# GCN bias inside the product, tanh read from PSUM, new instruction lists, and the first x on ScalarE's queue

## The chip, the cores and the metric

The kernel runs on all eight cores of one Trainium2 chip. Each core computes 8 of the 64 graphs and holds a copy of all weights; the cores exchange nothing. The metric is the device time of one execution in microseconds, that of the slowest core. The kernel before takes 105.12 us as the median of 3 runs (104.62 to 105.87).

## The reference

The input x is 64 graphs of 128 nodes with 256 features, adj is 128 x 128 per graph, all fp32. Four graph layers follow one another; each is f(x, adj) + x and then a normalisation over the features (no gain, eps 1e-5):

- Layer 0: a hypergraph convolution with W1 (256 to 512), relu, layer norm, a second convolution with W2 (512 to 256), plus a residual.
- Layer 1: graph attention with W (256 x 256): scores, a masked softmax, a weighted sum, elu.
- Layer 2, the GCN, which the change touches: A is (adj != 0) with ones on its diagonal, deg the sum of its rows, dinv = deg^-0.5. The result is tanh(dinv_i * sum_j A_ij dinv_j (x W)_j + b), with a bias vector b of 256 numbers.
- Layer 3: an attention over sums, with Wqk and Wv.

## The kernel before

A core's 8 graphs are worked on in 4 groups g of 2 graphs (q). Nodes lie on the 128 partitions. Every engine has a list of steps written out by hand, `PE_ORDER`, `DVE_ORDER`, `ACT_ORDER` and `POOL_ORDER` (lines 7 to 41); `run` walks a list and issues each step's instructions, so an engine does its steps strictly in that order, and semaphores carry the dependences from engine to engine. SyncE (SP) issues all loads on its one queue, in the order of lines 307 to 326: the first half of adj, x of the first two graphs, W1, b1, x of the next two, gamma, W2, the second half of adj, and so on.

Each group owns two of the eight PSUM banks (2g and 2g+1); bank 6 is also the place of early weight products, bank 7 (`SPARE`) that of warming products and of `wa_product`.

The steps that matter here:

- Start: `warm` (TensorE multiplies ones while it waits for adj, L357), `mask_of`, `HT_of`, `B_inv`, `HTB_dve` and `weights_of` (DVE, from adj: L694, L654, L659, L664, L644), `S_product` (L405), `S_of` (ACT, L882), `D_inv` (DVE, L669 to L674), `D_rows` (L412), `D_row_copy` (ACT, L886), `px` (L428), `px_scaled` (DVE, L688), and then the first hidden products `ha:0`, `hb:0` (L352 on raw_w) and `ha:1` (L346).
- W2: `g_parts` (DVE, L600 and L603) sums the rows of W2 weighted by gamma, four instructions; `g_sum` (L364) multiplies it out; `W2_center` (L619) subtracts; `b_parts` (L600, L603) and `b_sum` (L370) do the like with beta. The second products `ya`, `yb` (L473, L476) need the centred W2.
- GpSimd (POOL): `AT_of` (L1037), `HTB_of` (L1032), `sq_sum` (L1055, L1057), `W2_low` (L1019), `xb_of` (L1050), `r_low_b` (L1023), `deg_rsqrt` (dinv by a power, L1044), and the small steps of each norm (`scale`: L1076 to L1083).
- GCN: `nx` (L538) multiplies x by A dinv, `nx_copy` (ACT, L898) copies, `agg` (L352 on raw_gcn) multiplies by the weights into PSUM, `agg_b` (DVE, L812) scales by dinv, adds the bias and writes V in SBUF, `tanh` (ACT, L973) works on V in place, `v2` (POOL, L1100) adds x, `v2_stat` (DVE, L725, L729) takes mean and variance, `scale2` (POOL) the root, `norm2` (DVE L744 and ACT L987, one graph each) applies them.
- Layer 3: `z` (L553), `x3T` (L504), `u` and `v` (L346 on wuv), `uz` (L823), `wrows` (L575), `w_max` (L829), `e_col` (L982), `p_sum` (L580), `p_of` (L833, L835), `v3` (L841), `norm3`, and the store.

A plain fp32 product of 256 columns shows as two MATMUL records in the trace, an f32r product as one. The split products (`W1`, `W2`, `WUV` as hi and lo parts) are f32r.

Of the kernel before, what the change touches and what calls it, by code (L numbers as in the profile page):

```python
# [1158 lines left out]
```

## Time and profile before

| | |
|---|---|
| median of 3 runs | 105.12 us (104.62 to 105.87) |
| the profiled execution's own time | 105.67 us |
| its span, slowest core (core 4) | 103.2 us |
| spans of the other cores | 99.7 to 101.6 us |
| busy: TensorE, DVE, ScalarE, GpSimd | 90.8, 75.1, 56.5, 55.9 us |

The span runs from the first to the last instruction of a core; the execution's time is 2.5 us longer. A share of busy time is an average over stages. The start of a matmul's record is when it was handed to the array, its end is modelled, so that consecutive products overlap in the records: the step from one start to the next is the cost of a product in a full stream.

### The profile page before, as it was taken

How to read it: one execution, taken by the hardware profiler on the slowest of the kernel's cores; microseconds unless marked ns; L12 is line 12 of the kernel's file. 1: busy time of each engine (PE TensorE's matmuls, PEld its weight loads, DVE VectorE, ACT ScalarE, POOL GpSimd, SP SyncE). 2: the span in 40 equal slices, each digit the busy share in tenths (PEclk: the TensorE clock that was granted, in tenths of full speed). 3: DMA queues.
4: the chain of work that ended last, by engine and by line, in shares of the span. 5: the costliest groups of instructions: out<-in, count | busy, mean ns of one | idle time of the engine just before them, and what ended most of it. 6: DMA issues, size and time to landing. Idle time of an engine off the chain costs nothing.

```text
span 103.2 us, 1896 instructions; the slowest of 8 cores (99.7 to 103.2 us)
## 1 busy us (share of the span) xinstructions
PE 90.8 (88%) x582; PEld 81.2 (79%) x582; DVE 75.1 (73%) x274; ACT 56.5 (55%) x142; POOL 55.9 (54%) x104
## 2 busy tenths in 40 slices
PE   5998982999999999899999999998899999999200
PEld 4788861989999999799896869887789889999200
DVE  1584709992477667972666979899689888999970
ACT  5016156008986761844939999995574763643020
POOL 2020000725959999999999622434979254134450
PEclk9999999999999999999999999999999999999965
DMA  2889998983000000000000000000000000004214
GB/s 79 122 211 111 238 267 141 190 287 100 0 0 0 0 0 10 0 0 0 0 10 0 0 0 0 3 0 0 0 0 0 6 0 0 0 6 102 102 61 142
DMA packets 5017, 5.64 MB, mean 55 GB/s; under 512 B 1168, under 2 KB 3728, under 8 KB 5008
## 3 DMA queue, kind: packets, MB, share of 16 engines
q1 hardware_dynamic: 5008, 5.52, 22.7%
q8 instruction: 5, 0.08, 0.3%
q14 instruction: 4, 0.03, 0.1%
HBM read 4.47 MB, written 1.05 MB: 54 GB/s over the span
## 4 chain that ended last, share of the span: by engine, by line
POOL 33%; DVE 19%; PE 12%; DMA 11%; ACT 10%; issue 7%; SPq 3%; POOLq 1%; DVEq 0%; ACTq 0%
DMA raw_w<-in_w_t 11%; POOL rstd L1080 6%; DVE bn L725 4%; POOL r_lo L1023 4%; POOL VY L1055 4%; POOL xb L1050 4%; PE ps L473 3%; PE ps L346 3%; POOL VY L1100 2%; DVE VY L841 2%; DVE X L744 2%; POOL vare L1076 2%; POOL dinv L1044 2%; ACT VY L973 2%; PE ps L389 2%
## 5 line engine op out<-in xcount | busy, mean ns | idle before, releaser
L987 ACT ACTIVATE X<-VY,nmr,rstd 128x256 f32<-128x256 f32 x15 | 9.0, 602 | 10.9 <-POOL nmr L1083 10.9
L1076 POOL TENSOR_TENSOR vare<-mv,eps 128x2 f32<-128x2 f32 x15 | 3.6, 237 | 16.6 <-DVE mv L729 16.6
L725 DVE BATCH_NORM_STATS2 bn<-VY 128x6 f32<-128x256 f32 x32 | 12.0, 414 | 0.4 <-POOL VY L1100 0.4
L1080 POOL TENSOR_TENSOR rstd<-vare,neg_half 128x2 f32<-128x2 f32 x15 | 10.5, 701 | 0.0
L922 ACT ACTIVATE r<-ps,b_sb 128x256 f32<-128x256 f32 x16 | 6.7, 473 | 6.7 <-PE ps L352 3.4
L744 DVE TENSOR_SCALAR X<-VY,mv,rstd 128x256 f32<-128x256 f32 x17 | 6.9, 407 | 3.7 <-POOL rstd L1080 3.0
L346 PE MATMUL ps<-wuv_hi,FT_hi 128*128 128x256 f32 x32 | 9.6, 299 | 0.0
L346 PE MATMUL ps<-wuv_hi,FT_lo 128*128 128x256 f32 x32 | 9.0, 281 | 0.0
L346 PE MATMUL ps<-wuv_lo,FT_hi 128*128 128x256 f32 x32 | 9.0, 281 | 0.0
L1032 POOL TENSOR_TENSOR HTB<-HT,Binv 128x256 f32<-128x256 f32 x2 | 1.2, 614 | 14.2 <-DVE Binv L659 14.2
L882 ACT ACTIVATE S<-ps 128x256 f32<-128x256 f32 x4 | 1.5, 384 | 12.8 <-PE ps L405 12.8
L352 PE MATMUL ps<-raw_gcn,FTP 128*128 128x256 f32 x32 | 7.8, 385 | 0.7 <-ACT FTP L898 0.7
L357 PE MATMUL ps<-ones 128*128 128x256 f32 x18 | 6.8, 535 | 1.2 <-DVE ones L590 1.2
L352 PE MATMUL ps<-raw_gat,FTP 128*128 128x258 f32 x32 | 7.6, 380 | 0.0
L346 PE MATMUL ps<-FT_hi,w_hi 128*128 128x256 f32 x24 | 7.6, 316 | 0.0
L476 PE MATMUL ps<-w_hi,r_hi 128*128 128x258 f32 x24 | 7.3, 303 | 0.0
L352 PEld LDWEIGHTS ps<-raw_gcn,FTP 128*128 128x128 f32 x32 | 5.8, 190 | 1.8 <-ACT FTP L898 1.1
L1100 POOL TENSOR_TENSOR VY<-VY,X 128x512 f32<-128x512 f32 x4 | 5.2, 1297 | 3.6 <-ACT VY L973 3.6
L476 PE MATMUL ps<-w_hi,r_lo 128*128 128x258 f32 x24 | 6.8, 283 | 0.0
L476 PE MATMUL ps<-w_lo,r_hi 128*128 128x258 f32 x24 | 6.8, 283 | 0.0
L346 PE MATMUL ps<-FT_lo,w_hi 128*128 128x256 f32 x24 | 6.8, 282 | 0.0
L346 PE MATMUL ps<-FT_hi,w_lo 128*128 128x256 f32 x24 | 6.7, 281 | 0.0
(144 smaller groups left out, 292.9 us busy)
## 6 DMA issues: line engine op xcount, KB each, us to landing
raw_w<-in_w_t SPq DMA_DIRECT2D x2, 512.0 KB, 9.3
out_x<-X SPq DMA_DIRECT2D x3, 256.0 KB, 2.6
adj_run<-in_adj_t SPq DMA_DIRECT2D x2, 256.0 KB, 7.3
X<-in_x SPq DMA_DIRECT2D x2, 256.0 KB, 7.8
X<-in_x SPq DMA_DIRECT2D x1, 512.0 KB, 9.9
raw_qk_t<-in_wqk_t SPq DMA_DIRECT2D x1, 512.0 KB, 8.7
raw_gat_t<-in_gat_w_t SPq DMA_DIRECT2D x1, 256.0 KB, 8.4
raw_gat<-in_gat_w SPq DMA_DIRECT2D x1, 256.0 KB, 8.9
```

What stands on the lines that cost most here:

```text
L346: last = mm(dst, left(s, k), right(w, k), start=k == 0 and n == 0, stop=k == KD - 1 and n == len(PARTS) - 1)
L352: last = mm(dst, left(k), right(k), start=k == 0, stop=k == KD - 1)
L357: mm(ps[:, SPARE, 0:D], ones[:, 0:N], ones[:], start=True, stop=True)
L476: last = mm(dst, R[s][:, g, k, q, :], W2[w][:, k, :], start=k == 0 and n == 0, stop=k == KH - 1 and n == len(PARTS) - 1)
L725: T.bn_stats(bn6[:, layer, g, q, :], V[:, g, q, :]).then_inc(s_bn[layer], 1)
L744: T.tensor_scalar(X[:, g, q, :], V[:, g, q, :], mv[:, layer, g, q, 0:1], rstd[:, layer, g, q:q + 1], ALU.subtract, ALU.mult).then_inc(s_xn ...
L922: last = A(r[:, g, m, :, :].rearrange("p q n -> p (q n)"), hidden_rows(g, m), ACT.Relu, bias=b1_sb[:, m:m + 1])
L987: A(X[:, g, q, :], V[:, g, q, :], ACT.Identity, scale=rstd[:, layer, g, q:q + 1], bias=nmr[:, layer, g, q:q + 1]).then_inc(s_xna[layer], 1)
L1023: P.tensor_tensor(R[1][:, g, back, :, :], r[:, g, back, :, :], R[0][:, g, back, :, :].bitcast(fp32), ALU.subtract).then_inc(s_rlo_b, 1)
L1076: P.tensor_tensor(vare[:, layer, g, :], mv[:, layer, g, :, 1], eps[:], ALU.add).then_inc(s_vare[layer], 1)
L1080: P.tensor_tensor(rstd[:, layer, g, :], vare[:, layer, g, :], neg_half[:, 0:G], ALU.pow).then_inc(s_rstd[layer], 1)
L1100: P.tensor_tensor(V[:, g, :, :], V[:, g, :, :], X[:, g, :, :], ALU.add).then_inc(s_v2, G)
```

## The change

The bias goes into the product. agg(g) issues after its two fp32 products a third one, f32r, over 24 rows: its left side holds sqrt(deg) of the graph's nodes (split in three rows that sum to it exactly enough), its right side the bias (split likewise), so that dinv times the PSUM result is the old sum plus b. `agg_b` and its eight DVE instructions are gone, and `tanh` reads PSUM directly with dinv as its scale, one instruction for a graph instead of one for a group. What the rows need is new: `degree_roots` (three small DVE instructions, after dinv), a transpose at the end of `wa_product` (which therefore waits for them), `roots` in `wa_cols` (one DVE instruction of 24 x 1024 from PSUM), and `bias_rows` (five small DVE instructions on 24 partitions). They lie in the R tiles of group 0, which nothing else uses.

The load of x of the first two graphs leaves SP's queue and is the first thing that ScalarE does, on its own queue. All four lists are written anew.

```diff
 PE_ORDER = """
-    warm:0 warm:1 warm:2 warm:3 warm:4 S_product:0 warm:5 warm:6 warm:7 D_rows:0 S_product:1 px:0 D_rows:1 warm:8
-    ha:0 px:1 hb:0 g_sum ha:1 ya:0 yb:0 S_product:2 b_sum hb:1 D_rows:2 S_product:3 ss:0 px:2 D_rows:3 qk_product
-    ha:2 wa_product hb:2 px:3 ya:1 py:0 ha:3 yb:1 ss:1 hb:3 ya:2 py:1 x1T:0 yb:2 ss:2 ya:3 x1T:1 wh:0 py:2 yb:3 ss:3
+    warm:0 warm:1 warm:2 warm:3 warm:4 S_product:0 warm:5 S_product:1 D_rows:0 px:0 warm:6 warm:7 D_rows:1 ha:0 px:1
+    hb:0 ha:1 g_sum hb:1 S_product:2 ya:0 b_sum yb:0 D_rows:2 S_product:3 ss:0 px:2 qk_product ha:2 py:0 D_rows:3
+    ya:1 hb:2 yb:1 ss:1 px:3 x1T:0 ya:2 wa_product py:1 yb:2 ss:2 ha:3 hb:3 wh:0 ya:3 py:2 x1T:1 yb:3 ss:3
...
-    agg:1 nx:2 agg:2 nx:3 z:0 x3T:0 agg:3 u:0 x3T:1 z:1 x3T:2 wrows:0 z:2 u:1 u:2 wrows:1 p_sum:0 v:0 p_sum:1
-    wrows:2 x3T:3 z:3 v:1 u:3 p_sum:2 v:2 wrows:3 v:3 p_sum:3
+    agg:1 nx:2 z:0 x3T:0 agg:2 nx:3 u:0 agg:3 wrows:0 x3T:1 z:1 v:0 u:1 x3T:2 p_sum:0 z:2 wrows:1 z:3 x3T:3 u:2
+    p_sum:1 v:1 u:3 wrows:2 v:2 p_sum:2 wrows:3 v:3 p_sum:3
...
 DVE_ORDER = """
-    const mask_of:0 HT_of:0 B_inv:0 HTB_dve:0 weights_of:0 HT_of:1 B_inv:1 HTB_dve:1 D_inv:0 D_inv:1 px_scaled
-    PT_first PT_of:1 W1_low g_parts px_low:1 HT_of:2 weights_of:1 B_inv:2 W2_center b_parts b2_halved HT_of:3
+    const HT_of:0 B_inv:0 weights_of:0 HTB_dve:0 HT_of:1 B_inv:1 HTB_dve:1 D_inv:0 D_inv:1 px_scaled mask_of:0
+    PT_first PT_of:1 W1_low px_low:1 g_parts HT_of:2 weights_of:1 HT_of:3 B_inv:2 W2_center b_parts B_inv:3 D_inv:2
...
 ACT_ORDER = """
...
-    score_of:3 h_exp:2 e_exp:3 norm1:1 wh_scaled:3 nx_copy:1 h_exp:3 norm1:2 tanh:0 nx_copy:2 tanh:1 norm1:3 norm2:0
...
+    nx_copy:0 score_of:3 h_exp:2 e_exp:3 norm1:1 tanh:0 wh_scaled:3 nx_copy:1 ATd_of:3 h_exp:3 norm1:2 norm2:0
...
 POOL_ORDER = """
-    identity AT_of:0 HTB_of:2 sq_sum:0 HTB_of:3 W2_low xb_of:0 h_rstd:0 sq_sum:1 deg_rsqrt xb_of:1 r_low_b:1
+    identity AT_of:0 AT_of:1 HTB_of:2 HTB_of:3 sq_sum:0 W2_low h_rstd:0 xb_of:0 r_low_b:1 sq_sum:1 scale0:0
...
-    h_rstd:3 UV_low scale0:3 scale1:0 scale1:1 scale1:2 v2:0 scale1:3 scale2:0 v2:1 v2:2 scale2:1 scale2:2 v2:3
+    h_rstd:3 UV_low scale0:3 scale1:0 scale1:1 v2:0 scale1:2 scale2:0 scale1:3 v2:1 v2:2 scale2:1 scale2:2 v2:3
...
-            sp.dma_start(flat_x[:, 0:G, :], x[:, 0:G, :]).then_inc(l_x[0], 16)
...
+                pe.wait_ge(s_roots, 3)
+                nc.tensor.transpose(ps[0:3 * NGRAPH, SPARE, ROOTS:ROOTS + N],
+                                    root_parts[:].rearrange("p j c -> p (j c)").bitcast(fp32), ident[:]).then_inc(s_wamm, 1)
...
             def agg(g):
+                pe.wait_ge(l_gcn, 16)
+                pe.wait_ge(s_bias, 5)
                 pe.wait_ge(s_fthi[2], done(g))
-                pe.wait_ge(l_gcn, 16)
-                for q in range(G):
-                    plain_product(graph_rows(g, q), lambda k: FTP[:, g, k, q, :],
-                                  lambda k: raw_gcn[:, k, :]).then_inc(s_agg, 1)
+                for q in range(G):
+                    for k in range(KD):
+                        mm(graph_rows(g, q), FTP[:, g, k, q, :], raw_gcn[:, k, :], start=k == 0, stop=False)
+                    mm(graph_rows(g, q), root_rows(g * G + q), bias_parts, start=False, stop=True).then_inc(s_agg, 1)
...
-            def agg_b(g):
-                dve.wait_ge(l_gcnb, 16)
-                dve.wait_ge(s_dinv, 1)
-                for q in range(G):
-                    dve.wait_ge(s_agg, each(g, q))
-                    T.scalar_tensor_tensor(V[:, g, q, :], graph_rows(g, q), dinv[:, g, q:q + 1], gcnb_row[:],
-                                           ALU.mult, ALU.add).then_inc(s_aggb, 1)
...
+            def x_first():
+                act.dma_start(X[:, 0, :, :], x[:, 0:G, :]).then_inc(l_x[0], 16)
...
             def tanh(g):
-                act.wait_ge(s_aggb, done(g, G))
-                A(V[:, g, :, :], V[:, g, :, :], ACT.Tanh).then_inc(s_th, G)
+                for q in range(G):
+                    act.wait_ge(s_agg, each(g, q))
+                    A(V[:, g, q, :], graph_rows(g, q), ACT.Tanh, scale=dinv[:, g, q:q + 1]).then_inc(s_th, 1)
```

## Rows read from the trace of the kernel before

**Rows 1.** The page: busy time, share of the span and instructions of each engine.
```profile
PE 90.8 (88%) x582; PEld 81.2 (79%) x582; DVE 75.1 (73%) x274; ACT 56.5 (55%) x142; POOL 55.9 (54%) x104
```

**Rows 2.** Spans and granted TensorE clock of three cores.
```profile
core 3: 101.6 us, clock 0.976
core 4: 103.2 us, clock 0.979
core 5: 99.7 us, clock 0.989
```

**Rows 3.** TensorE's waits, core 4: us in total, times, longest.
```profile
PE ps L364 <- DVE g_part L603: 2.3, 1, 2.3
PE ps L352 <- ACT FTP L898: 0.7, 1, 0.7
PE ps L498 <- DVE VY L769: 0.5, 2, 0.3
```

**Rows 4.** Stages of core 4: us; PE, PEld, DVE, ACT, POOL busy; clock, DMA, GB/s.
```profile
70.00:75.00 5.00, 4.31 (x27) 3.81 (x26) 4.11 (x16) 2.95 (x5) 3.54 (x10) 1.00 0.00 0
90.00:95.00 5.00, 5.00 (x45) 5.00 (x44) 4.97 (x19) 2.00 (x5) 2.26 (x8) 1.00 0.23 56
```

**Rows 5.** The start of core 4, in order of time: start us, us, instruction.
```profile
3.74 0.43 DVE L694 TENSOR_SCALAR negb<-adj_run 128x512 f32<-128x512 f32 x1 [2.40 <-DMA adj_run<-in_adj_t]
4.08 0.28 DVE L654 TENSOR_SCALAR_CACHE_REDUCE HT<-adj_run 128x128 f32<-128x128 f32 x1
...
10.56 1.92 PE L352 MATMUL ps<-FTP,raw_w 128*128 128x256 f32 x8
```

**Rows 6.** Core 4, from W2's landing to its first use.
```profile
15.41 0.35 DVE L600 TENSOR_SCALAR g_part<-raw_w,gamma_sb 128x256 f32<-128x256 f32 x1 [3.19 <-DMA raw_w<-in_w_t]
...
17.48 0.67 PE L364 MATMUL ps<-g_part,mean_sq 128*128 128x256 f32 x2 [2.35 <-DVE g_part L603]
```

**Rows 7.** Core 5, two lines: duration ns min/median/max, first and last start.
```profile
L364 PE MATMUL ps<-g_part,mean_sq x2: 379/379/379, 14.3 to 14.5; 128*128 128x256 f32 x2
L580 PE MATMUL ps<-ecol,ones x8: 165/210/251, 82.8 to 92.4; 128*128 128x2 f32 x8
```

**Rows 8.** A short stage of core 4 while the first loads arrive; columns as before.
```profile
2.00:2.50 0.50, 0.50 (x2) 0.41 (x2) 0.00 (x0) 0.22 (x2) 0.00 (x0) 1.00 0.79 279
```

**Rows 9.** Core 3: what TensorE waited for at its start.
```profile
PE ps L405 <- DVE HTB L644: 1.4, 1, 1.4
```

**Rows 10.** Core 4, groups by line: count, busy us, mean ns, idle before.
```profile
L812 DVE SCALAR_TENSOR_TENSOR VY<-ps,dinv,gcnb_row 128x256 f32<-128x256 f32 x8 | 3.5, 478 | 0.0
L973 ACT ACTIVATE VY<-VY 128x512 f32<-128x512 f32 x4 | 2.5, 623 | 0.4 <-DVE VY L812 0.4
L969 ACT ACTIVATE VY<-ps 128x256 f32<-128x256 f32 x8 | 2.9, 396 | 0.0
```

**Rows 11.** Core 4, neighbouring f32r products: one start to the next is the step.
```profile
83.80 0.28 PE L346 MATMUL ps<-wuv_hi,FT_hi 128*128 128x256 f32 x1
...
83.92 0.28 PE L346 MATMUL ps<-wuv_lo,FT_hi 128*128 128x256 f32 x1
```

**Rows 12.** Core 4, the GCN stage in order of time.
```profile
65.62 1.67 PE L352 MATMUL ps<-raw_gcn,FTP 128*128 128x256 f32 x7
...
70.58 0.61 ACT L973 ACTIVATE VY<-VY 128x512 f32<-128x512 f32 x1
...
70.82 1.05 PE L538 MATMUL ps<-ATd,X 128*128 128x128 f32 x8
71.33 1.27 POOL L1100 TENSOR_TENSOR VY<-VY,X 128x512 f32<-128x512 f32 x1 [1.30 <-ACT VY L973]
...
75.43 0.73 PEld L553 LDWEIGHTS ps<-X,adjTm 128*128 128x128 f32 x4 [0.18 <-issue]
```

**Rows 13.** Core 4, the end: the last product, and what follows it.
```profile
95.77 0.28 PE L580 MATMUL ps<-ecol,ones 128*128 128x2 f32 x2
...
96.57 0.14 DVE L833 RECIPROCAL prec<-ps 128x2 f32<-128x2 f32 x1
```

More of the change, by code:

```diff
@@ L25 @@
+    v1:2 v2_stat:0 norm1:2 v1_pos:3 norm2:0 v1:3 norm1:3 x3_low:0 v2_stat:1 v2_stat:2 uz:0 norm2:1 w_max:0 x3_low:1
+    norm2:2 v2_stat:3 norm2:3 uz:1 x3_low:2 p_of:0 w_max:1 v3:0 x3_low:3 p_of:1 uz:2 norm3:0 v3:1 w_max:2 uz:3
+    norm3:1 p_of:2 w_max:3 v3:2 p_of:3 v3:3 norm3:2 norm3:3
 """
 ACT_ORDER = """
-    table S_of:0 S_of:1 D_row_copy W1_high r_a:0 px_high:1 r_b:0 r_sq:0 S_of:2 W2_high beta_row r_a:1 S_of:3
-    adjTm_of:0 adjTm_of:1 h_mean2:0 px_high:2 r_b:1 uv_raw r_sq:1 adjTm_of:2 r_a:2 r_b:2 px_high:3 ATd_of:0 r_sq:2
@@ L34 @@
-    norm2:3 adjTm_of:3 x3_high:3 z_of:3 e_col:2 norm3:0 norm3:1 e_col:3 norm3:2
+    x_first table S_of:0 S_of:1 D_row_copy W1_high r_a:0 px_high:1 r_b:0 S_of:2 r_a:1 r_sq:0 r_b:1 beta_row W2_high
+    adjTm_of:0 S_of:3 h_mean2:0 adjTm_of:1 px_high:2 r_sq:1 r_a:2 uv_raw norm0:0 h_mean2:1 r_b:2 r_sq:2 px_high:3
+    ATd_of:0 ATd_of:1 x1_copy:0 ATd_of:2 r_a:3 h_mean2:2 r_b:3 UV_high wh_cols:0 norm0:1 r_sq:3 adjTm_of:2
+    adjTm_of:3 x1_copy:1 h_mean2:3 score_of:0 norm0:2 e_exp:0 x1_copy:2 wh_cols:1 wh_scaled:0 score_of:1 h_exp:0
@@ L35 @@
+    e_exp:1 norm0:3 wh_cols:2 wh_scaled:1 x1_copy:3 score_of:2 h_exp:1 e_exp:2 norm1:0 wh_cols:3 wh_scaled:2
+    nx_copy:0 score_of:3 h_exp:2 e_exp:3 norm1:1 tanh:0 wh_scaled:3 nx_copy:1 ATd_of:3 h_exp:3 norm1:2 norm2:0
+    nx_copy:2 z_of:0 tanh:1 x3_high:0 norm1:3 tanh:2 nx_copy:3 norm2:1 tanh:3 x3_high:1 norm2:2 z_of:1 e_col:0
+    norm2:3 x3_high:2 z_of:2 x3_high:3 e_col:1 z_of:3 norm3:0 e_col:2 norm3:1 e_col:3 norm3:2
 """
 POOL_ORDER = """
-    identity AT_of:0 HTB_of:2 sq_sum:0 HTB_of:3 W2_low xb_of:0 h_rstd:0 sq_sum:1 deg_rsqrt xb_of:1 r_low_b:1
@@ L210, in w_rows_of, with root_rows @@
             return rows_of(g, 1)[:, :, 0:N]
+        ROOTS = WA + 2 * KD
+        idle = [R[s][0:3 * NGRAPH, 0, :, :, :].rearrange("p k q n -> p (k q n)") for s in range(2)]
+        roots = idle[0].rearrange("p (j n) -> p j n", n=N)
+        bias_hi, bias_parts = idle[1][:, 0:D], idle[1][:, D:2 * D]
+        def root_rows(j):
+            return roots[:, j, :]
         def hidden_rows(g, m):
@@ L843, in v3 @@
                 statistics(3, g, s_v3)
-            run((const, g_parts, b_parts, W2_center, b2_halved, wa_cols, smask_cols, degrees, weights_of, W1_low, HT_of,
+            run((const, g_parts, b_parts, W2_center, b2_halved, wa_cols, degree_roots, bias_rows, smask_cols, degrees, weights_of, W1_low, HT_of,
                  B_inv, HTB_dve, D_inv,
                  PT_of, PT_first, px_scaled, mask_of, px_low, x3_low, r_high_a, r_high_b, r_low_a, norm0, norm1, norm2, norm3, h_var, y_of,
-                 v0, e_mask, e_rec, v1_pos, v1, agg_b, v2_stat, uz, w_max, p_of, v3), DVE_ORDER)
+                 v0, e_mask, e_rec, v1_pos, v1, v2_stat, uz, w_max, p_of, v3), DVE_ORDER)
         @block.scalar
@@ L1000, in norm3 @@
                 norm_apply(3, g)
-            run((table, W1_high, beta_row, W2_high, uv_raw, UV_high, S_of, D_row_copy, px_high, x1_copy, nx_copy, x3_high,
+            run((x_first, table, W1_high, beta_row, W2_high, uv_raw, UV_high, S_of, D_row_copy, px_high, x1_copy, nx_copy, x3_high,
                  ATd_of, adjTm_of, r_a, r_b, r_sq, h_mean2, wh_cols, score_of, e_exp, wh_scaled, h_exp, tanh, z_of,
```

66 lines of the change are left out of this document (44 added, 22 removed).

## The prediction

> **What bounds the kernel now.** I read the page's busy table first: TensorE is busy 90.8 us of 103.2 [rows 1]. Such a share is an average, so I read the stages next: in 90 to 95 us TensorE is busy without a break and DVE nearly so (4.97 of 5), while in 70 to 75 us TensorE has 0.7 us free [rows 4]. Then TensorE's waits: on core 4 it waited once for 2.3 us, for the last `g_parts` instruction, once for 0.7 us for `nx_copy`, and twice, 0.5 us together, for `y_of` [rows 3]. Little else interrupts it from the first hidden product (10.56 us) [rows 5] to the last `p_sum` (95.77 us) [rows 13].
>
> The spans and one product's place then tell why core 4 is the slowest. On core 5 `g_sum` starts at 14.3 us and the last product at 92.4 [rows 7], which are 78.1 us; on core 4 it is 17.48 and 95.77 [rows 6, 13], 78.3 us. So everything behind `g_sum` costs the same on both, and the cores differ (99.7 and 103.2 us [rows 2]) by what comes before it. On core 4 that is W2, which `g_parts` waited for until 15.41 [rows 6]; on core 3 (101.6 us) it is adj, for which `S_product:0` waited 1.4 us [rows 9]. The metric takes the worst core, so it is a start problem on top of a TensorE-bound body.
>
> The profiled execution took 105.67 us for a span of 103.2, so 2.5 us lie around it, and it stands 0.55 us over the median of 105.12. My sum is made on core 4's 103.2 and on core 3's 101.6.
>
> **The change, part by part.**
>
> *a, start.* `mask_of:0` is taken from in front of `HT_of:0`: the mask started at 3.74 and `HT_of` at 4.08 [rows 5], 0.34 us. `S_product:1` now precedes `D_rows:0` and two warming products move behind `px:0`, so `S_of:1` no longer delays `D_row_copy`: I estimate 0.4 us more, where the chain and not a load is last. Against it stands x on its own queue. Landing adj may be delayed by anything between nothing and the time of a full x transfer, 256 KB at the 279 GB/s of [rows 8]: 0.94 us. Ends: -0.85 (both gains, no delay) to +0.6 us (only the mask, full delay). I take -0.4, nearer to the first, since half of x was behind adj in the same engines already. On core 4 the other loads on SP are issued a slot of 0.4 us earlier, also W2.
>
> *b, the W2 wait.* `ha:1` (12 f32r products of 0.12 us, the step of [rows 11], 1.44 us) moves ahead of `g_sum`. On core 4 TensorE was free at 17.48 - 2.35 = 15.13 [rows 6]; it now arrives at 15.13 - 0.4 + 1.44 = 16.2. `g_parts` took from 15.41 to 17.4; with W2 0.4 earlier it ends at 17.0. So `g_sum` starts at 17.1 instead of 17.48 with 1.44 us of work already done: a and b together give -1.8 us on core 4. Ends: -2.2 (start gain in full, W2 earlier still) and -1.0 (W2 not earlier and adj late). On core 3, where W2 was in time, b costs: `px_low:1` now stands before `g_parts` and TensorE reaches `g_sum` about when they end, +0.15 us, and a alone is -0.4.
>
> *c, new waits behind it.* `AT_of:1` and both `HT_of` now precede `HTB_of:2`, `S_product:2` stands before `ya:0`, and `b_sum` between `ya:0` and `yb:0`, 1.5 us earlier behind `g_sum` than before. Following DVE's list from `g_sum`, `HTB_of:2` is ready some 0.3 us after TensorE arrives, and `b_parts` about as TensorE arrives. I take +0.35; ends 0 and +0.9 (`b_parts` as slow as where POOL's `sq_sum` runs beside them).
>
> *d, added to TensorE.* Eight f32r products at 0.12 [rows 11], 0.96 us; a transpose of 128 columns, two records of 0.11 us (`px`'s and `nx`'s 128-column products step so: eight in 1.05 [rows 12]), 0.22. Sum +1.18. A product over 24 rows has never run here; it could pay for its weight load (four loads of 128 columns take 0.73 us, 0.18 each [rows 12]), then +1.7; less than 0.12 it cannot cost for 256 columns. I take 0.12, since neighbouring f32r products hide each its own load.
>
> *e, idle regained.* `z:0` and `x3T:0` now stand between `nx:2` and `agg:2` and fill the 0.7 us wait; `AT_of:1` leaves POOL's full stretch, and the `y_of` waits, 0.5 us [rows 3], shrink. I take -1.0; ends 0 and -1.6. What must hold: `z:0` needs norm2 of group 0. Before, from `agg:0`'s end (67.3) to `z:0` (75.43) passed 8.1 us [rows 12]; TensorE now reaches `z:0` at about 72.4 (the end of `nx:2`, 71.87, and 0.24 us each for the longer `agg:0` and `agg:1`). The new chain is tanh's second half, 0.4 us [rows 10], `v2` 1.27, and from `v2`'s end (72.60) to `z:0` 2.8 us as before [rows 12], which makes 4.5; I add 0.6 us of queueing: 5.1 us, ready at 72.6 with the longer `agg:0`. That is a narrow fit, 0.2 us, and it is the step I trust least.
>
> *f, DVE and ACT.* DVE loses `agg_b`, 3.5 us, and gains nine small instructions and the 24 x 1024 `roots`, all of it far ahead of layer 2. The nearest row for `roots` is `agg_b`'s 0.478 us for 256 columns from PSUM [rows 10]: between 0.5 and 1.9 us, I take 1.2, in a stretch that TensorE bounds. ACT's tanh goes from 4 x 0.623 to 8 x 0.396 (the PSUM exponential of `h_exp` is the nearest row) [rows 10], +0.7 us, in a place where it was busy 2.95 of 5 [rows 4]. In itself none of this moves the end, because TensorE is full there. DVE was late only at the very end: `p_of:3` ran at 96.57, 0.6 us after the last product could be read [rows 13]. I take -0.2; ends -0.5 and +0.2.
>
> *g, the new wait in `wa_product`.* It now waits for POOL's dinv and three DVE steps, and `ha:3`, `wh:0` and all behind it would wait too. But it also moved behind `ya:2`; counting both lists on from `g_sum` with the durations of before, I estimate that dinv is out 2 us before TensorE arrives. Cost nothing; if POOL were over 2 us late, the rest would be paid one to one.
>
> Sum, core 4: 103.2 - 1.8 + 0.35 + 1.18 - 1.0 - 0.2 = 101.7. Core 3: 101.6 - 0.4 + 0.15 + 0.35 + 1.18 - 1.0 - 0.2 = 101.7. Both kinds of late core meet at the same place; the worst of eight will be a little above, 101.9. With 2.5 around it: **104.4 us**, 0.7% under the median.
>
> **The rivals.**
>
> *F, the start pays in full* and the list does what it aims at: a = -0.85, c = 0, e = -1.6, f = -0.5. Core 3 gives 101.6 - 0.85 + 0.15 + 1.18 - 1.6 - 0.5 = 100.0, core 4 103.2 - 2.2 + 1.18 - 1.6 - 0.5 = 100.1. With 0.4 for the worst of eight and 2.5: 103.0 us. For it: the body's waits are exactly where the lists differ. Against it: W1 is needed at once when `ha:0` starts, and no list brings its load forward by more than the 0.4 us.
>
> *Q, x delays adj.* All eight cores' first work waits for adj, and core 3 shows that 1.4 us of lateness goes through whole [rows 9]. If x takes half of the early bandwidth, a is +0.6: core 3 101.6 + 0.6 + 0.15 + 0.35 + 1.18 - 1.0 - 0.2 = 102.7, time 105.2, no change. The Trainium skill's page "DMA: Bandwidth & Descriptors", section "Queues, rings and completion order", says that each DMA engine goes round robin between the queues it has work for, packet by packet, which is this rival; by it a separate queue is no privilege for x but a tax on adj.
>
> *S, `z:0` comes too early in TensorE's list* and the end is slower. Place: `z:0`, `x3T:0` before `agg:2`, `nx:3`. If the chain from `agg:0` keeps its old length, TensorE stands 3.3 us (75.7 - 72.4), and agg:2 and nx:3 behind it. From 5 us of chain on, every 0.1 us is paid. Half of that, 1.65, with the 0.7 us not regained: 101.9 + 1.65 + 0.7 = 104.25, time 106.7 us. For it: `v2:0` ran on POOL 0.7 us after tanh's start, and POOL, DVE and ACT queues all stand in between. Against it: `tanh:0` started 3.3 us after the last `agg:0` product [rows 12], and just that time is what the change takes away.
>
> **How the numbers follow.** Chances: main 0.42 (its own range 103.6 to 105.4), F 0.26, Q 0.12, S 0.17, anything else 0.03. A measurement of this kernel tells about 1% from no change, 104.07 and 106.17. Faster by over 1%: F and three tenths of main, 0.38. Slower: most of S and a little of Q and of the rest, 0.18. Same: 0.44. The range reaches down to F and up to half of S: 102.9 to 106.4.
>
> **What would show it.** For a: `ha:0` earlier than adj's landing plus 6.4 us, and no later landing of adj. For b: the wait of L364's product under 1.2 us on every core. For d: 0.12 us from the bias product's start to the next product. For e: no TensorE wait over 0.3 us before `z:0`, `agg:2` and the first three `y_of` products. For g: no wait before `wa_product`'s transpose. The prediction is wrong if the distance from `ha:0` to the last `p_sum` changes by more than 1 us from 85.2, less core 4's 2.35.

## The result, and the profile after

The changed kernel took 111.83 us (median, 111.05 to 112.29), the kernel before 104.87 us on the same chip: a ratio of 1.064, 95% interval 1.058 to 1.071. The forecast was 104.4 us in a range of 102.9 to 106.4, so it missed by 7.4 us and had the sign wrong. The profiled execution took 111.65 us for a span of 109.5 us.

The spans come first. Three of the eight cores, against three of before [rows 2]:

```profile
core 0: 104.6 us, clock 0.986
...
core 4: 109.5 us, clock 0.944
core 5: 105.1 us, clock 0.987
```

Two things are to be seen. The fastest cores are some 5 us slower than core 5 was before (99.7), so there is a loss that every core has. And the cores now lie 5 us apart, where they lay 3.5 us apart, with a lower clock on core 4. So there is a second loss that differs from core to core.

**The uneven loss is in the start.** From the page of the changed kernel (its slowest core, 4): TensorE, its granted clock and the traffic in 40 slices.

```profile
PE 95.6 (87%) x589; PEld 83.8 (77%) x589; DVE 74.0 (68%) x275; ACT 57.1 (52%) x146; POOL 56.8 (52%) x104
PE   5902999989999999999899999999999999999300
PEclk9995569999999999999999999999999999999955
GB/s 29 81 125 300 389 198 157 255 64 6 0 0 0 0 0 3 6 0 3 0 0 6 0 0 3 0 0 0 0 0 6 0 0 0 0 20 82 96 39 153
```

TensorE has a hole in the third and fourth slice (5.5 to 11 us), the clock is down from the fourth slice to the sixth, and after that TensorE's row is full. The waits of TensorE on this core, to be held against [rows 3]:

```profile
PE ps L419 <- DVE HTB L707: 4.6, 1, 4.6
PE ps L369 <- DVE ones L606: 1.2, 1, 1.2
PE ps L512 <- DVE VY L812: 0.4, 1, 0.4
PE ps L504 <- POOL VY L1096: 0.2, 1, 0.2
PE ps L376 <- DVE g_part L619: 0.2, 1, 0.2
```

The wait for `g_parts` (2.3 us before) is down to 0.2 and that for `nx_copy` (0.7) is gone, as the prediction said. But `S_product:0` waits 4.6 us for DVE's `HTB`, and DVE waits for adj. The start in order of time:

```profile
8.79 0.29 DVE L697 TENSOR_SCALAR_CACHE_REDUCE HT<-adj_run 128x128 f32<-128x128 f32 x1 [7.44 <-DMA adj_run<-in_adj_t]
...
10.15 1.20 PE L419 MATMUL ps<-HTB,HT 128*128 128x130 f32 x4 [4.59 <-DVE HTB L707]
...
16.29 1.03 PE L364 MATMUL ps<-FTP,raw_w 128*128 128x256 f32 x4
```

adj is first read at 8.79 us, where it was 3.74 [rows 5], and the first hidden product is at 16.29 instead of 10.56. That is 5.73 us, of which 5.05 are adj's. The way from adj to the first hidden product took 7.50 us here and 6.82 before, although the new order had shortened it: core 0, where adj came at 5.6 us, needed 5.6 us for it. What lengthened it on core 4 is the clock, in its stages (columns as in [rows 4]):

```profile
5.00:10.00 5.00, 0.56 (x2) 0.11 (x1) 1.18 (x9) 0.00 (x0) 0.00 (x0) 0.86 0.92 170
10.00:15.00 5.00, 4.85 (x20) 4.65 (x21) 2.50 (x16) 2.09 (x4) 0.63 (x1) 0.50 0.97 343
```

After 4.6 us of idleness TensorE was granted 0.50, that is 1.2 GHz, for the whole stretch from 10 to 15 us. The durations say the same. The eight records of `px` took 1.91 us on this core and 1.06 us on core 0:

```profile
13.29 1.91 PE L442 MATMUL ps<-S,X 128*128 128x128 f32 x8
```

The clock's row alone can mislead. On cores 1 and 6 `px` took 1.84 and 1.92 us behind waits of 3.6 and 3.0 us, yet their row reads 1.00 for the same stretch: the clock records of these two cores begin only at 14.2 and 13.9 us.

The issues of the same core (KB each, us from issue to landing; two issues of adj, their median):

```profile
adj_run<-in_adj_t SPq DMA_DIRECT2D x2, 256.0 KB, 8.1
...
X<-in_x ACTq DMA_DIRECT2D x1, 256.0 KB, 8.2
```

adj and x were issued at the same time (0.74 us) and landed at nearly the same time: 8.0 us later for this half of adj, as `HT_of` at 8.79 shows, and 8.2 us for x. Which core is late goes with what its loads moved meanwhile (the last figure is GB/s). Core 4 of the changed kernel, then core 6 of the kernel before:

```profile
2.00:8.00 6.00, 3.56 (x9) 2.48 (x8) 0.00 (x0) 0.65 (x2) 0.00 (x0) 1.00 0.85 97
...
2.00:8.00 6.00, 6.00 (x20) 4.91 (x20) 3.54 (x20) 0.61 (x3) 0.64 (x1) 1.00 0.83 104
```

In the changed kernel the four cores with 97 to 147 GB/s read adj at 7.4 to 8.8 us, the four with 180 to 201 at 5.2 to 6.2. Before, two cores moved 104 GB/s as well and six 178 to 194, but adj was alone at the head of the queue and was read at 3.6 and 3.7 us on those two.

**The even loss is in the body.** From the first hidden product to the last `p_sum` every core now takes 85.8 us; before it was 82.4 to 82.7 us on every core but core 4, and 85.2 on that one with its 2.3 us for W2. One `agg` group of the changed kernel, in order of time; a plain fp32 product is two records, so x4 is the fp32 work of one graph:

```profile
83.93 1.03 PE L562 MATMUL ps<-raw_gcn,FTP 128*128 128x256 f32 x4
84.89 0.38 PE L563 MATMUL ps<-r_lo,r_hi 24*128 24x256 f32 x1
85.20 1.13 PE L562 MATMUL ps<-raw_gcn,FTP 128*128 128x256 f32 x4
86.26 0.38 PE L563 MATMUL ps<-r_lo,r_hi 24*128 24x256 f32 x1
86.57 0.43 PE L591 MATMUL ps<-ident,wcol 128*128 128x128 f32 x2
```

It takes 2.64 us from 83.93 to 86.57. The same group in the kernel before:

```profile
76.84 1.89 PE L352 MATMUL ps<-raw_gcn,FTP 128*128 128x256 f32 x8
78.51 0.36 PE L346 MATMUL ps<-wuv_hi,FT_hi 128*128 128x256 f32 x1
```

1.67 us. The two bias products thus cost 0.97 us together, 0.48 each, where the forecast had 0.12. Where the time goes is seen in the weight loads of another group of the changed kernel:

```profile
69.10 0.80 PEld L562 LDWEIGHTS ps<-raw_gcn,FTP 128*128 128x128 f32 x4
70.23 0.18 PEld L563 LDWEIGHTS ps<-r_lo,r_hi 24*128 24x128 f32 x1 [0.33 <-issue]
```

The loads of the 128-row products lie beside the product that runs. The 24-row load waits 0.33 us for nothing that the profile shows, and starts at 70.23, the very start of its own product: it lies beside nothing. All eight do so, 2.7 us of such idleness of the load side together.

### The profile page after: what moved, and what is told of

It is laid out like the page before. It is cut to its first block, busy times and chain, and to the rows that moved or that the text cites. A ratio compares the mean times of both kernels' runs of the same rounds, so it can differ in the third digit from the quotient of the medians.

```text
span 109.5 us, 1908 instructions; the slowest of 8 cores (104.5 to 109.5 us)
## 1 busy us (share of the span) xinstructions
PE 95.6 (87%) x589; PEld 83.8 (77%) x589; DVE 74.0 (68%) x275; ACT 57.1 (52%) x146; POOL 56.8 (52%) x104
## 4 chain that ended last, share of the span: by engine, by line
PE 39%; POOL 25%; DVE 16%; DMA 7%; ACT 5%; issue 4%; POOLq 1%; DVEq 0%; ACTq 0%
DMA adj_run<-in_adj_t 7%; PE ps L562 7%; PE ps L364 6%; POOL xb L1089 5%; PE ps L552 4%; PE ps L545 4%; POOL VY L1094 3%; DVE VY L876 3%; DVE bn L768 3%; POOL r_lo L1062 3%; PE ps L419 3%; POOL rstd L1119 3%; PE ps L518 2%; PE ps L563 2%; POOL dinv L1083 2%
## 5 line engine op out<-in xcount | busy, mean ns | idle before, releaser
L1076 POOL TENSOR_SCALAR_AFFINE_SELECT AT<-HT 128x512 f32<-128x512 f32 x2 | 1.3, 634 | 21.2 <-DVE HT L697 21.2
L1119 POOL TENSOR_TENSOR rstd<-vare,neg_half 128x2 f32<-128x2 f32 x15 | 11.3, 751 | 0.0
L562 PE MATMUL ps<-raw_gcn,FTP 128*128 128x256 f32 x32 | 8.6, 392 | 0.0
L419 PE MATMUL ps<-HTB,HT 128*128 128x130 f32 x16 | 3.6, 362 | 4.7 <-DVE HTB L707 4.6
L742 DVE TENSOR_TENSOR FT_lo<-ps,FT_hi 128x512 fp32r<-128x512 f32 x7 | 4.8, 683 | 4.0 <-ACT FT_hi L928 2.4
L419 PEld LDWEIGHTS ps<-HTB,HT 128*128 128x128 f32 x16 | 3.0, 257 | 5.6 <-issue 5.5
L697 DVE TENSOR_SCALAR_CACHE_REDUCE HT<-adj_run 128x128 f32<-128x128 f32 x8 | 1.9, 280 | 7.4 <-DMA adj_run<-in_adj_t 7.4
## 6 DMA issues: line engine op xcount, KB each, us to landing
X<-in_x SPq DMA_DIRECT2D x1, 256.0 KB, 10.4
```

The costliest lines, as they stand in the source:

```text
L419: last = mm(incidence_of(g)[:, q, :], HT[:, g, q, :], HTB[:, g, q, :], start=True, stop=True)
L562: mm(graph_rows(g, q), FTP[:, g, k, q, :], raw_gcn[:, k, :], start=k == 0, stop=False)
L1119: P.tensor_tensor(rstd[:, layer, g, :], vare[:, layer, g, :], neg_half[:, 0:G], ALU.pow).then_inc(s_rstd[layer], 1)
```

## The experiments

Each of them is the changed kernel with the edit that stands over it, if nothing else is said. The quantities are the first instruction of DVE that reads adj ("adj"), the first hidden product ("ha"), and from there to the last `p_sum` ("body"), over the eight cores of the profiled execution. The ratios are to the kernel before in the same series of runs (its medians were 104.87 us beside the changed kernel, 105.25 beside e1 to e5, 105.79 beside e6, e8, e9 and e11, 105.58 beside the others).

| kernel | adj, us | ha, us | body, us | longest span | median, us | ratio and interval |
|---|---|---|---|---|---|---|
| before | 3.4 to 4.9 | 10.0 to 11.3 | 82.4 to 82.7 (85.2) | 103.2 | | 1 |
| changed | 5.2 to 8.8 | 11.2 to 16.3 | 85.8 to 85.9 | 109.5 | 111.83 | 1.064 [1.058, 1.071] |
| e1 x on SP | 3.4 to 4.6 | 9.3 to 11.1 | 85.8 to 86.1 | 105.1 | 107.56 | 1.022 [1.015, 1.029] |
| e3 128 rows | 4.8 to 9.1 | 10.4 to 16.8 | 83.1 to 83.3 | 107.4 | 108.99 | 1.037 [1.030, 1.044] |
| e4 both | 3.4 to 5.1 | 9.6 to 11.9 | 83.2 to 83.7 | 102.7 | 104.58 | 0.994 [0.991, 0.997] |
| e5 before, x on ACT | 4.8 to 9.2 | 11.6 to 17.9 | 82.4 to 82.6 | 107.8 | 109.33 | 1.037 [1.028, 1.047] |

**e1_x_on_sp**: x of the first two graphs goes back to SP's queue, behind adj.

```diff
+            sp.dma_start(flat_x[:, 0:G, :], x[:, 0:G, :]).then_inc(l_x[0], 16)
...
-    x_first table S_of:0 S_of:1 D_row_copy W1_high r_a:0 px_high:1 r_b:0 S_of:2 r_a:1 r_sq:0 r_b:1 beta_row W2_high
+    table S_of:0 S_of:1 D_row_copy W1_high r_a:0 px_high:1 r_b:0 S_of:2 r_a:1 r_sq:0 r_b:1 beta_row W2_high
```

> The changed kernel with only the load of the first x put back on SyncE's queue, behind the first adj. Theory Q (the two queues share the engines, and adj pays): the first adj lands at 3.4 to 4.9 us again instead of 5.2 to 8.8, the first hidden product starts at 9.9 to 11.3 us instead of 11.2 to 16.3, and the worst span falls from 109.5 to about 105; time 106.5 to 107.5 us, ratio to before 1.015 to 1.025. The stretch from the first hidden product to the last p_sum stays at 85.8 us. Rival: adj is late because the chip's memory is busy at that time in all programs (the lists or the queue have no part in it): adj stays at 5 us and later, time 111 us.

adj is read as early as before, the cores' spans lie within 1.5 us again (103.6 to 105.1), and the body stays at 85.8 us. So the uneven loss is x's queue and nothing else of the change, and the even one is not.

**e3_pad128**: the bias product over 128 rows, x still on ScalarE's queue. The rows behind the 24 are zeros in both operands.

```diff
-                    mm(graph_rows(g, q), root_rows(g * G + q), bias_parts, start=False, stop=True).then_inc(s_agg, 1)
+                    mm(graph_rows(g, q), root_rows(g * G + q), full_bias, start=False, stop=True).then_inc(s_agg, 1)
...
+                T.memset(full_roots.bitcast(fp32), 0.0)
+                T.memset(full_bias.bitcast(fp32), 0.0)
```

> The changed kernel, x still on ScalarE's queue, with the bias product widened from 24 to 128 rows by rows of zeros (two more memsets on DVE before adj arrives). Theory T (a product over 24 rows uses another part of the array, and TensorE drains before and after it): the bias product's step falls from 0.40 us in sum to 0.12 us, and the stretch from the first hidden product to the last p_sum falls by 8 x 0.28 = 2.2 us, from 85.8 to 83.6. Theory P (the change from fp32 to f32r and back costs it): nothing changes, 85.8 us. Time 109.5 us by T, 111.8 by P, with the late adj in both.

The body falls to 83.2 us, as theory T says. The product is f32r between fp32 ones as before, so the change of type (theory P) is not what costs. adj is as late as in the changed kernel.

**e4_x_sp_pad128**: both edits together.

> Both edits together: x back on SyncE's queue, bias product over 128 rows. If both theories hold, the first hidden product starts as in the kernel before or 0.3 us sooner and the stretch to the last p_sum takes 83.6 us (82.7 before); time 104.0 to 105.2 us, ratio 0.99 to 1.00. If the new lists carry a further loss, it shows here alone: over 105.5 us.

The two edits account for the whole loss: the two prices below make 7.4 us, and the changed kernel is 7.25 us over e4, on another chip. e1 against e4, in the same series, is the price of 24 rows in place of 128: 107.56 - 104.58 = 2.98 us, 0.37 us for each of eight products. e3 against e4 is the price of x's queue: 108.99 - 104.58 = 4.41 us. The body falls to 83.2 us in both kernels with 128 rows. e4 is the only one that beats the kernel before, by 0.6%.

**e5_before_x_act**: the kernel before, with nothing changed but x of the first two graphs issued first by ScalarE on its queue.

```diff
+            def x_first():
+                act.dma_start(X[:, 0, :, :], x[:, 0:G, :]).then_inc(l_x[0], 16)
...
-            sp.dma_start(flat_x[:, 0:G, :], x[:, 0:G, :]).then_inc(l_x[0], 16)
```

> The kernel before with one edit: the first x is loaded from ScalarE's queue, ahead of its table load. Theory Q: adj lands at 5 to 9 us, and the whole lateness goes through: 108 to 110 us, ratio 1.03 to 1.05. Rival (the lists make the start sensitive, not the queue): 105 us.

The old order pays for it too, 109.33 - 105.25 = 4.08 us; its body is untouched. Two of its cores:

```profile
core 0: 101.5 us, clock 0.983
...
core 3: 107.8 us, clock 0.957
```

and TensorE's first product on core 3, which before waited 1.4 us [rows 9]:

```profile
10.65 1.20 PE L404 MATMUL ps<-HTB,HT 128*128 128x130 f32 x4 [4.83 <-DVE HTB L643]
```

Core 0, at 101.5 us, is hardly slower than the 101.0 it took before. The loss is a matter of which core is unlucky, and of eight cores some always are.

**e6_x_act_late**: the 128-row product, and x on ScalarE's queue but issued only once the first half of adj has landed. If sharing is what delays adj, adj must now be on time.

```diff
-    x_first table S_of:0 S_of:1 D_row_copy W1_high r_a:0 px_high:1 r_b:0 S_of:2 r_a:1 r_sq:0 r_b:1 beta_row W2_high
+    table x_first S_of:0 S_of:1 D_row_copy W1_high r_a:0 px_high:1 r_b:0 S_of:2 r_a:1 r_sq:0 r_b:1 beta_row W2_high
...
+                act.wait_ge(l_adj[0], 16)
```

> The changed kernel with the bias product over 128 rows, and x on ScalarE's queue as in the change, but issued only when the first adj has landed. Theory Q (adj is late because its packets share the engines with x's in the first microseconds, not because a second queue exists): adj lands at 3.4 to 5.1 us, as with x on SyncE's queue, worst span 101.5 to 103.5, time 104.3 to 105.5 us. Rival (a second queue in use slows the first as such, or ScalarE's queue starts slowly): adj is on time but x or W1 comes over 2 us late and the time is 107 us or more.

113.82 us, ratio 1.075 [1.066, 1.084]. adj was read at 3.9 to 6.0 us, against 4.8 to 9.1 with x beside it (e3), so without x it is early again, though not quite as early as in e4. But x then took 9.1 to 11.5 us to land, and TensorE waited for it. That is the outcome of the expectation's rival, and theory Q's 104.3 to 105.5 us was far off. Core 6:

```profile
PE ps L445 <- DMA X<-in_x: 4.7, 1, 4.7
PE ps L422 <- DVE HTB L712: 2.2, 1, 2.2
```

x is needed 3.6 us behind adj's first read at the full clock (core 0 of the changed kernel, 5.6 to 9.2 us). A later issue moves the loss from one load to the other. Sharing of the DMA engines is not the whole account either. On core 6 x was issued at 6.01 us, and in the trace's packets the first of its queue starts at 9.50: 3.5 of the 9.1 us passed before it moved anything. On core 4 of the changed kernel the first one started 1.8 us after the issue. What x waited for, no run here shows.

**e8_x_sp_no_bias**: x on SP's queue, and the eight bias products left out, so that the GCN layer's bias is not added.

```diff
-                    mm(graph_rows(g, q), root_rows(g * G + q), bias_parts, start=False, stop=True).then_inc(s_agg, 1)
...
+                    last.then_inc(s_agg, 1)
```

> The changed kernel with x back on SyncE's queue and the bias product left out: the bias is not added at all, everything else stays, the rows for it are still made. It prices the product. By theory T the 24-row product costs 0.40 us each against 85.8 us for the stretch with it: 85.8 - 3.3 = 82.5 us; and against the 128-row product's 83.2 us the difference is 8 x 0.12 = 1.0 us, so 82.2 to 82.5 us. Time 103.6 to 104.2 us. If the products' time is hidden in part, the stretch stays over 82.8 us.

105.91 us, ratio 1.002 [0.999, 1.005], body 83.2 us: as long as with eight 128-row products (e4). TensorE's waits on core 4 say where their time is:

```profile
PE ps L553 <- DVE X L788: 0.3, 1, 0.3
...
PE ps L592 <- DVE wcol L859: 0.2, 1, 0.2
```

Two waits appear that e4 doesn't have, at `nx:1` and at `wrows:0`. On core 4 it is 2.19 us from the start of `agg:0` to that of `nx:1` in e4 and 2.20 here, 0.3 of them the wait. So 128-row bias products cost TensorE about 1 us and the end nothing, since others are late there. It also says that the new lists' body would be 0.6 us longer than the old one's (82.6) even with no bias product.

**e9_warm**: the changed kernel with ten more warming products ahead of `S_product:0`. If the clock takes a part of the loss, keeping TensorE busy should give it back.

```diff
-    warm:0 warm:1 warm:2 warm:3 warm:4 S_product:0 warm:5 S_product:1 D_rows:0 px:0 warm:6 warm:7 D_rows:1 ha:0 px:1
+    warm:0 warm:1 warm:2 warm:3 warm:4 warm:10 warm:11 warm:12 warm:13 warm:14 warm:15 warm:16 warm:17 warm:18 warm:19 S_product:0 warm:5 S_product:1 D_rows:0 px:0 warm:6 warm:7 D_rows:1 ha:0 px:1
```

> The changed kernel as it is (x on ScalarE's queue, 24-row product) with ten more warming products ahead of the first incidence product, 4.5 us of them. Theory C (where adj is 5 us late TensorE idles, its granted clock falls to half, and the work behind it runs at that level for a while: 1.9 us on the worst core on top of the lateness): on cores where adj lands after 8 us, the first hidden product starts at adj plus 5.6 us instead of plus 7.5; on cores with adj at 5 us it starts about 4 us later than without them. Worst span 107.5 to 108 instead of 109.5; time about 110 us. Rival (the extra delay comes from W1 or x landing late as well): still adj plus 7.3 to 7.5 us on the late cores.

110.82 us, ratio 1.048 [1.043, 1.053]. Its core 1, where adj was read even later than on core 4 of the changed kernel:

```profile
L697 DVE TENSOR_SCALAR_CACHE_REDUCE HT<-adj_run x8: 277/280/287, 9.7 to 21.9; 128x128 f32<-128x128 f32 x8
```

(durations in ns, then the first and last start in us), `px` and the first hidden product on it, and the stage from 10 to 15 us:

```profile
13.36 1.06 PE L442 MATMUL ps<-S,X 128*128 128x128 f32 x8
...
15.34 0.85 PE L364 MATMUL ps<-FTP,raw_w 128*128 128x256 f32 x3
```

```profile
10.00:15.00 5.00, 3.90 (x26) 3.08 (x25) 3.79 (x24) 1.99 (x4) 0.63 (x1) 1.00 1.01 311
```

From adj to the first hidden product it is 15.34 - 9.73 = 5.6 us, against 16.29 - 8.79 = 7.5 us in the changed kernel: the granted clock stayed at 1.00 (2.4 GHz), `px` took 1.06 us and not 1.91, and the path from adj was 1.9 us shorter. Cores 5 and 6, where adj was first read at 9.3 us, needed 5.6 us too, as theory C says. Core 3 (8.5 us) needed 6.3, as its extra products were still running when `HTB` was ready. The worst span is 108.8 us, 0.8 over theory C's range. On cores where adj was early the extra products stood in the way: the earliest `ha` moved from 11.2 to 13.3 us. It treats the consequence. Against the changed kernel (1.048 and 1.064) it gains 1.6 points; the two ran on two chips, so only the ratios to before may be held together.

**e11_pad64**: as e4, but the product over 64 rows instead of 128 (in the bias's operand too).

```diff
-        full_roots = R[0][:, 0, :, :, :].rearrange("p k q n -> p (k q n)")
+        full_roots = R[0][0:64, 0, :, :, :].rearrange("p k q n -> p (k q n)")
```

> The changed kernel with x back on SyncE's queue and the bias product over 64 rows (40 of zeros). Theory T (any product that uses fewer rows of the array than its neighbours drains it): the stretch from the first hidden product to the last p_sum stays near 85.8 us, as with 24 rows. Rival (only the smallest row group does so): 83.2 us, as with 128 rows.

One execution: 107.28 us, body 85.8 to 87.2 us. The product of 64 rows shows what that of 24 showed, on core 4:

```profile
L567 PEld LDWEIGHTS ps<-r_lo,r_hi x8: 182/183/183, 64.1 to 80.1; 64*128 64x128 f32 x8
...
  issue: 2.7, 8
```

So it isn't the 24 rows in themselves that are dear. It is a height below the 128 of the neighbours. Whether 64-row products in a row of their own would pay it too, no run shows. In e4's kernel, timed again as e13, the group with 128 rows runs on core 4 like this:

```profile
76.01 1.02 PE L566 MATMUL ps<-raw_gcn,FTP 128*128 128x256 f32 x4
76.68 0.47 PE L567 MATMUL ps<-r_lo,r_hi 128*128 128x256 f32 x1
76.99 1.03 PE L566 MATMUL ps<-raw_gcn,FTP 128*128 128x256 f32 x4
77.66 0.47 PE L567 MATMUL ps<-r_lo,r_hi 128*128 128x256 f32 x1
77.97 0.38 PE L595 MATMUL ps<-ident,wcol 128*128 128x128 f32 x2
```

1.96 us in all, 0.15 a bias product, against 0.48. From the bias product's start to the next product it is 0.31 us here and in the changed kernel alike: the pause lies in front of it.

**e13_x_sp_pad128_again** is the kernel of e4, timed again in more rounds on another chip.

> The same kernel as e4_x_sp_pad128 (x of the first two graphs back on SP's queue behind adj, the bias product widened to 128 rows, the rest of the change kept), timed in more rounds beside the three that follow. If the ratio of 0.994 of its first timing was the kernel's and not the chip's, it comes again: 0.991 to 0.997. Rival: it was that chip, and the rest of the change is worth nothing; then 0.998 to 1.003. Body (first hidden product to the last p_sum) 83.2 us on every core, adj first read at 3.4 to 5.1 us.

104.62 us, ratio 0.993 [0.989, 0.996]: the gain of 0.7% is the kernel's. Its body was 83.1 to 84.0 us; core 4 had the longest, with a wait of 0.6 us for x of the first graphs.

**e14_x_sp_no_bias_again** is that of e8, beside it.

> The same, with the eight bias products left out (the GCN layer's bias is then not added, so its output is not the reference's). Theory: the 0.96 us of eight 128-row products is covered by waits that TensorE has in the same stretch, so this has the same body (83.2 us) and the same ratio as the kernel before it in this call, within 0.3%. Rival: they are paid in full, 0.96 us of 105: the ratio is 0.9% under that of the kernel before it.

105.65 us, ratio 1.002 [0.999, 1.006]. Both theories missed: leaving eight products out made the kernel 1.0 us *slower*, as the first pair had hinted. The body is the same (83.2 to 83.7) and so are the spans: over the timed executions the longest span has a median of 102.65 us against 102.55 in e13. The 1.0 us lies outside the spans: an execution takes 2.0 us more than its longest span in e13, and 2.85 in e14; earlier it was 2.0 in e4 and 2.9 in e8, and for the kernel before it was 2.5 to 2.6 in every series. What makes it, no run here shows.

**e12_lists**: e4's kernel, with three moves in the lists to take the last small waits away.

```diff
-    ya:1 hb:2 yb:1 ss:1 px:3 x1T:0 ya:2 wa_product py:1 yb:2 ss:2 ha:3 hb:3 wh:0 ya:3 py:2 x1T:1 yb:3 ss:3
+    ya:1 hb:2 yb:1 ss:1 px:3 x1T:0 ya:2 py:1 yb:2 wa_product ss:2 ha:3 hb:3 wh:0 ya:3 py:2 x1T:1 yb:3 ss:3
...
-    bias_rows r_high_a:2 norm0:0 r_low_a:2 h_var:1 r_high_b:2 degree_roots y_of:1 wa_cols px_low:3 v0:1 r_high_a:3
+    bias_rows r_high_a:2 norm0:0 r_low_a:2 h_var:1 r_high_b:2 y_of:1 px_low:3 v0:1 degree_roots wa_cols r_high_a:3
...
-    deg_rsqrt h_rstd:1 r_low_b:2 sq_sum:2 xb_of:1 xb_of:2 xb_of:3 scale0:1 h_rstd:2 r_low_b:3 sq_sum:3 scale0:2
+    h_rstd:1 deg_rsqrt r_low_b:2 sq_sum:2 xb_of:1 xb_of:2 xb_of:3 scale0:1 h_rstd:2 r_low_b:3 sq_sum:3 scale0:2
```

> x on SP's queue, the bias product over 128 rows, and three small moves in the hand-written orders, each aimed at one wait that the trace of the kernels above shows: on POOL HTB_of:2 goes ahead of AT_of:1 and h_rstd:1 ahead of deg_rsqrt, on DVE y_of:1, px_low:3 and v0:1 go ahead of degree_roots and wa_cols, on TensorE py:1 and yb:2 go ahead of wa_product. Theory (the new order spends 0.6 us in waits that it made itself): TensorE's waits for HTB of graph 2 (0.2) and for y_of of group 1 (0.4) go, the body falls from 83.2 to 82.6 us, and the ratio is 0.5% under that of the first kernel of this call. Rival (the queues behind the moved instructions are as full, the waits move to the next product): the body stays at 83.1 to 83.4 us and the ratio is the same within 0.3%.

111.91 us, ratio 1.062 [1.058, 1.066]: neither expectation, and a loss as large as the change's own. The 0.4 us at `py:1` is gone, and this is in its place (core 4, in order of time):

```profile
41.79 3.71 POOL L1092 TENSOR_TENSOR xb<-X,b_half 128x512 f32<-128x512 f32 x3
43.09 0.75 DVE L825 SCALAR_TENSOR_TENSOR VY<-xb,ps 128x256 f32<-128x256 f32 x2 [4.46 <-POOL xb L1092]
...
44.64 0.89 DVE L658 TENSOR_TENSOR root<-deg,dinv 128x8 f32<-128x8 f32 x1
...
46.03 0.39 PE L398 MATMUL ps<-ident,root_parts 128*24 128x128 f32 x1 [3.63 <-DVE root_parts L663]
```

I had put `v0:1` ahead of `degree_roots` on DVE. `v0:1` waits for POOL's `xb_of`, which stands behind POOL's full stretch, so the degree rows became 4.5 us late and TensorE stood 3.6 us before the transpose of `wa_product`. Two more waits stand around it, 0.9 us for `r_low_b` and 0.8 us for `roots`: 5.3 us in all. The stages of the same core show the rest:

```profile
45.00:50.00 5.00, 3.21 (x15) 3.15 (x16) 2.19 (x5) 0.00 (x0) 1.66 (x5) 0.57 0.01 2
50.00:55.00 5.00, 5.00 (x28) 4.77 (x28) 2.30 (x7) 2.79 (x8) 1.78 (x3) 0.75 0.00 0
```

The granted clock fell to 0.57 and 0.75 in the ten microseconds behind the wait, with no load in sight. The body of this core is 8.5 us longer (91.7 against 83.2), of which 5.3 are waits; the other 3.2 fit the clock, as the products there start 0.21 us apart (48.23 to 51.01) and not 0.12. Over the cores the body takes 89.6 to 91.7 us.

**e10_adj_act**: 128 rows; the first half of adj and then x are both issued by ScalarE, and SP's queue begins with W1.

```diff
-            sp.dma_start(adj_run[:, 0:HALF * N], adj_flat[:, 0:HALF * N]).then_inc(l_adj[0], 16)
...
+                act.dma_start(adj_run[:, 0:HALF * N], adj_t.rearrange("p g n -> p (g n)")[:, 0:HALF * N]).then_inc(l_adj[0], 16)
```

> Bias product over 128 rows; the first half of adj and then x of the first two graphs are both issued by ScalarE on its queue, adj ahead of x, and SP starts with W1. It tells apart what delays adj. If it is sharing with any other queue's transfers (theory), then x behind adj does no harm but W1 and what follows on SP now share with adj: adj is first read at 5 to 9 us on several cores, as with x on the second queue, and the time is 108 to 110. If it is x's load alone that disturbs adj (rival), adj is first read at 3.4 to 5.1 us on every core, and the time is 104.5 to 105.5. If ScalarE's queue as such is slow (second rival), adj is late by a like amount on all eight cores, with little spread.

One execution: 108.17 us, adj read at 4.9 to 7.2 us, TensorE waiting 2.7 to 3.2 us for `HTB` on four cores, and body 83.2. Now x is behind adj on the same queue, and adj is still late: x's load as such isn't what does it. On core 0, where adj came early, x was the late one:

```profile
PE ps L444 <- DMA X<-in_x: 2.2, 1, 2.2
```

So either a second stream of any load delays adj, or the queue of ScalarE is slow by itself. This run doesn't part the two, as the spread (2.2 us) is wider than that of one queue (0.9 to 1.9) but narrower than with x and adj apart (3.6 to 4.4). That adj was late on SP's own queue in e3 and e5 shows that ScalarE's queue cannot be the whole account. Loads of 256 KB took long on SP's queue too, up to 10.4 us (changed kernel, core 4).

## Why the prediction was wrong

**The step that failed first is a, the start.** It allowed for x's queue a price of "the time of a full x transfer", 0.94 us, at 279 GB/s [rows 8], and took -0.4. Measured on core 4: +5.73 us. The direction was in the text, as rival Q, with its mechanism, and with a chance of 0.12 and a price of 0.6. Three things were wrong in it. Its bound took a rate from one half microsecond of one core, 279 GB/s; core 4 of the changed kernel moved 97 GB/s from 2 to 8 us, and cores 2 and 6 of the kernel before 104. It took the delay as if x went through once, and adj with it; but they landed together 8 us after their issue, where adj alone landed after 3.0. Why some cores' loads are this slow, no run isolates. And it reckoned only with the delay, not with the idle TensorE's clock. On core 4 the sum, made as the prediction makes it, is: 103.2 + 5.73 (start) + 0.52 (body, 85.24 to 85.76) + 0.06 (what follows the last `p_sum`) = 109.5 us, the measured span. A small slip beside it: the end of -0.85 for "both gains" adds 0.34 and 0.4, which make 0.74.

The Trainium skill's page "DMA: Bandwidth & Descriptors", section "Queues, rings and completion order", with its round robin between queues packet by packet, was cited for Q. The trace agrees with it in that x and adj, issued together, landed within 0.2 us of each other on core 4. It does not account for the low rate of some cores, nor for the 3.5 us before x's first packet in e6. The rule told the direction. Only a run could tell the size, 4.1 to 4.4 us of kernel time (e5, e3 against e4), since the rows of before held a single queue.

**The second is d, what is added to TensorE.** "I take 0.12, since neighbouring f32r products hide each its own load": measured 0.48 in the changed kernel, and 0.15 with 128 rows. Its upper end (0.18 for an unhidden load) was also too low, as the pause of 0.33 us before the load is not in any row of before. In time it is 2.98 us (e1 against e4) where the sum had 0.96 us for these products altogether. The Trainium skill's page "TensorEngine Tiling (Array Packing)", section "Key Properties", says that a change of the tiling mode drains TensorE. That a plain product of fewer rows is such a change is my reading; by it the rule spoke against this change, and the prediction did not weigh it. The trace agrees with it: the load of each 24-row and each 64-row product (e11) starts only 0.33 us later, and that of a 128-row one doesn't. That a drain is what fills the 0.33 us is not shown: the rows show only the pause, and that it goes with the height.

**What held.** On the seven undisturbed cores the prediction's terms for the body were +0.15 (b), +0.35 (c), +1.18 (d), -1.0 (e): +0.68 us. e4 and e13, where d is near what it was taken for, give 83.2 us on most cores against 82.6, +0.6. That the sum comes so close is partly luck. e8 has the same 83.2 us without d's eight products, so they cost the body nothing there and e gave next to nothing without them.

- b: the wait for `g_parts` was 0.2 us, 0.4 on one core of e4; none has core 4's 2.3 us.
- c: waits of 0.2 us for `HTB_of` of the third group and 0.2 for `sq_sum`; `b_parts` showed none.
- e: the wait of 0.7 us for `nx_copy` is gone, the 0.5 us for `y_of` shrank to 0.4. The text wanted none over 0.3; this one is over.
- g and S: `wa_product` and `z:0` waited for nothing. S had a chance of 0.17 against Q's 0.12: the order was wrong. e12 shows, though, that g's price is real once the margin is gone: "the rest would be paid one to one" was too mild, by the clock and by the waits beside it.
- f: the order of size was right. `roots` took 1.20 us, as estimated; tanh from PSUM took 0.47 to 0.49 us a graph, not 0.396. The -0.2 at the end did not come: what follows the last `p_sum` grew by 0.06 us on core 4.
- a, without x's move: the mean of `ha` over the cores is 10.6 us before, 10.45 in e4 and 10.2 in e13, that is -0.2 to -0.4 of the -0.4 forecast. Where adj came last, the way from it to `ha` was 6.4 us in the old order (core 3 before) and 5.6 in the new one: both gains of a are real, 0.8 us for 0.74.

The two tests set at the end of the prediction both fired: adj landed later, and the body was 85.8 us where the text allowed 1 us around 82.85. The test set for d would not have served: 0.12 us from the bias product's start to the next product is 0.31 even with 128 rows (e13).

**What the gain of e4 is.** 0.67 and 0.96 us by the medians. On the second of the two chips the median of the longest span fell from 103.1 to 102.55 us, and what lies around it from 2.45 to 2.0; on the first, 102.9 to 102.6 and 2.5 to 2.0. The mean over the cores did not move (101.8 before and 101.8, then 101.9 and 101.9). So about half of the gain is the spread among cores, and half lies outside the spans, of unknown cause. The W2 wait that core 4 had in the profiled execution is a part of that spread; how often it occurs in the others isn't shown.

## What to carry to other kernels

Before moving a load to a queue of its own, ask which load the first instruction of the critical chain waits for. On one queue it is ahead of everything; beside a load on a second queue both land late, and here this cost 4 us of 105, ten times the 0.4 us of the issue slot that the move frees, because the slowest of eight cores sets the time. In a stream of 128-row products, a product of 24 rows padded with zeros to 128 cost 0.15 us in place of 0.48. In an order written by hand, an instruction that waits on a full engine must not stand ahead of one that TensorE waits for, and a wait of TensorE is to be priced with the clock it loses, not with its own length alone.
